# Layer kernel: another order of work in all five queues, fp32 scores for the first batch, a last output tile summed in two steps

## The chip, the core and the metric

The kernel runs on one core of one Trainium2 chip. The metric is the device time of one execution in microseconds, the median of several runs. A core has a TensorE (PE; its weight loads are listed as PEld), a VectorE (DVE), a ScalarE (ACT), a GpSimd (POOL) and a SyncE (SP) that here only issues DMAs; each works through a queue of its own in order, and the queues meet at semaphores.

## The reference

```python
xn = layernorm(x)                                   # x: (2, 1024, 128), eps 1e-5
# attention branch, one head of width 128
q = relu(xn @ Wq + bq); k = relu(xn @ Wk + bk); v = relu(xn @ Wv + bv)
e = q @ k.T / sqrt(128) - 10000 * causal
attn = softmax(e); a = relu((attn @ v) @ Wo + bo)
# feed-forward branch; fq = fp4 quantise and dequantise in blocks of 16 along the last axis
gate = fq(xn) @ fq(w_gate).T; up = fq(xn) @ fq(w_up).T      # inner width 352
h = silu(gate) * up
f = fq(h) @ fq(w_down).T
out = x + a + f
```

## The kernel before

The 2048 rows are 16 tiles of 128 rows, in four chunks of four tiles; a batch has eight tiles. x, the weights and all intermediate results stay in SBUF. Every engine's queue is one list of calls written out by hand; that order, and not a loop, sets what follows what.

Per chunk c: the rows are normalised (`layer_norm`), turned (`xnT`), multiplied to `kT`, `qT`, `vT`, and `vo` is v times Wo. For the feed-forward part the chunk is quantised (`max_x`, `block_scales`, `block_inverse` on VectorE, `normalise` on GpSimd, `magic` on ScalarE, `add_magic` and `take_magic` on VectorE, `dequantise` on GpSimd) and turned (`xqT`). The three feed-forward weights go through the same steps once.

Per attention place p (tile `order[p]`, with 1 to 8 key tiles): `score(p)` on TensorE, `row_max(p)` on VectorE, `exp(p)` on ScalarE, `turn_p` and its copy `empty_p`, `attend(p)` and its copy `empty_z`. There is one scores bank, so `score(p)` waits for `exp(p-1)`. Places 0 to 7 are the first batch, with 1 to 8 key tiles; place 15 is tile 9, with two.

Per feed-forward tile j: `gate_up(j)`, `tanh(j)`, `gate_h`, `up_h`, `max_h`, scales and inverse, `normalise(h)`, `magic`, `add_magic`, `take_magic`, `dequantise(h)`, `turn_h(j)` with its copy `empty_h`, `down(j)`, and `add_ffn(j)`, which adds x. `gate_up(j)` waits for `up_h(j-1)`. `add_out(t)` on GpSimd adds the two branches, and SyncE sends the tile out.

All TensorE results other than scores, gate and up pass through three shared banks in the order of the list `fills`: a fill waits until the fill three places before it has been copied out.

A product that must be accurate is either one fp32 product, for which TensorE runs two passes, or it is split (`split_product`, lines 946 to 948): both operands are cut into a high and a low part and three single passes are summed. ScalarE writes the high part (`high`), GpSimd the low part (`low_qk`, `low_weights`, `low_xq`). Scores are split from place `split_scores_from` on, where a half has at least two key tiles; gate and up always are.

The reciprocal root of the variance comes from a ScalarE root and three further VectorE steps for the first span of tiles (`root_spans`), and from twelve small VectorE steps for the others.

At the end every compute engine runs `redo_all`: it loads a flag (line 335), branches on it (line 336), and, where the scores could be too large, computes the attention anew. With this data the branch skips that code. SyncE waits for all outputs to land.

Of the kernel before, what the change touches and what calls it, by code (L numbers as in the profile page):

```python
# [21 lines left out]
ALU = mybir.AluOpType  # L22
ACT = mybir.ActivationFunctionType
# [6 lines left out]
P = 128  # L30
# [18 lines left out]
def layer_kernel(nc, x, wq, bq, wk, bk, wv, bv, wo, bo, w_gate, w_up, w_down, out):  # L49
# [19 lines left out]
    split_scores_from = 4  # L69
# [7 lines left out]
    def halves(p):  # L77
# [26 lines left out]
        ("w", 0), ("w", 1), ("w", 2), ("x", 0), ("x", 1), ("h", 0), ("x", 2), ("h", 1), ("x", 3), ("h", 2),  # L104
# [22 lines left out]
    root_spans = [0]  # L127
# [4 lines left out]
    act_norms = [2, 3, 4, 5, 6, 7, 8, 9, 10, 11, 12, 13, 14, 15]  # L132
    dve_norms = [0, 1]

    with ExitStack() as ctx:
# [22 lines left out]
        xq_high, xq_low = sb("xq_high", [P, tiles * P], F32R), sb("xq_low", [P, tiles * P], F32R)  # L158
        q_high, q_low = sb("q_high", [P, tiles * P], F32R), sb("q_low", [P, tiles * P], F32R)
# [51 lines left out]
        high_done = sem("high_done")  # L211
        xq_low_done = sem("xq_low_done")
# [33 lines left out]
        dve_out_done = sem("dve_out_done")  # L246
        ones_ready = sem("ones_ready")
# [101 lines left out]
        def _(sp):  # L349
# [28 lines left out]
        def _(pool):  # L378
# [61 lines left out]

            def low_part(low, full, high, key, done):
# [16 lines left out]

            def low_weights(n, key):
# [16 lines left out]
            low_qk("k", 1); dequantise(h_quant, 0); low_qk("q", 1); low_qk("k", 2); low_qk("q", 2)
            dequantise(x_quant, 2); low_xq(1); add_out(0); normalise(h_quant, 1); normalise(x_quant, 3); low_xq(2)
            normalise(h_quant, 2); dequantise(h_quant, 1); low_qk("q", 3); dequantise(x_quant, 3)
            normalise(h_quant, 3); dequantise(h_quant, 2); low_qk("k", 3); normalise(h_quant, 4)
            dequantise(h_quant, 3); add_out(1); normalise(h_quant, 5); dequantise(h_quant, 4)  # L480
            dequantise(h_quant, 5); add_out(2); normalise(h_quant, 6); add_out(3); dequantise(h_quant, 6)
            add_out(4); normalise(h_quant, 7); low_xq(3); add_out(5); normalise(h_quant, 8); dequantise(h_quant, 7)
# [654 lines left out]
```

## Time and profile before

| | |
|---|---|
| median of 3 runs | 110.64 us (110.45 to 110.65) |
| the profiled execution | 110.14 us, of which its span is 108.3 us |
| TensorE busy | 97.0 us, 90% of the span |
| VectorE busy | 87.6 us, 81% |
| ScalarE busy | 79.4 us, 73% |
| GpSimd busy | 62.2 us, 57% |
| mean granted TensorE clock | 0.996 of full speed |

The times of the trace count from the start of the span; the 1.84 us between span and execution time lie around it. Busy shares are means over stages. Matmuls are pipelined, so the start of the next one, not the listed duration, says how long one holds the engine.

### The profile page before, as it was taken

Reading aid. Unit: us, or ns where it says so; the run is one execution under the profiler, and the core shown is the slowest. Engines: PE = TensorE matmul, PEld = TensorE weight load, DVE = VectorE, ACT = ScalarE, POOL = GpSimd, SP = SyncE. Lnnn points to the kernel's source line nnn. Section 1 sums busy time; section 2 is a strip of 40 time slices with the busy share of each in tenths; the row PEclk is TensorE's granted clock in tenths of the full one; section 3 lists DMA queues with packets and bytes.
Section 4 is the critical chain, followed back from the end, with each engine's and each line's share of the span. In section 5 each row is a group of like instructions: output and inputs, shape, how many; then the busy total and the mean of one; then the engine's idle time right before and its main releaser. Section 6 shows DMA issues by size and latency. Waiting matters only on the chain.

```text
span 108.3 us, 2237 instructions
## 1 busy us (share of the span) xinstructions
PE 97.0 (90%) x682; PEld 84.2 (78%) x682; DVE 87.6 (81%) x291; ACT 79.4 (73%) x188; POOL 62.2 (57%) x94
## 2 busy tenths in 40 slices
PE   0994997966999999999999999999999999999930
PEld 0793464556684998688989998998999999999920
DVE  1399988897999799979899699969999499998310
ACT  0568798799999999889838749757755677866710
POOL 6007879823369998987945729851661507333340
PEclk9999999999999999999999999999999999999998
DMA  1991000000000000000000011000010000000120
GB/s 39 333 284 53 3 0 0 6 0 3 0 0 0 0 0 24 6 0 3 0 20 7 21 32 30 24 0 24 6 48 0 0 0 15 16 0 3 48 80 26
DMA packets 6493, 3.12 MB, mean 29 GB/s; under 512 B 912, under 2 KB 6480, under 8 KB 6480
## 3 DMA queue, kind: packets, MB, share of 16 engines
q1 hardware_dynamic: 5568, 2.43, 7.9%
q10 hardware_dynamic: 912, 0.54, 1.6%
q8 instruction: 6, 0.10, 0.4%
q14 instruction: 7, 0.06, 0.2%
HBM read 1.92 MB, written 1.05 MB: 27 GB/s over the span
## 4 chain that ended last, share of the span: by engine, by line
PE 86%; ACT 5%; POOL 3%; issue 1%; DVE 1%; POOLq 1%; ACTq 0%
PE shared L937 15%; PE shared L1040 14%; PE shared L1055 10%; PE shared L968 9%; PE gate L977 6%; PE shared L961 4%; PE scores L946 3%; PE scores L948 3%; PE scores L947 3%; PE scores L945 3%; PE gate L946 3%; PE up L946 2%; PE up L947 2%; PE gate L948 2%; PE up L948 2%; PE gate L947 2%
## 5 line engine op out<-in xcount | busy, mean ns | idle before, releaser
L433 POOL TENSOR_TENSOR h_q<-h_round,h_stat 128x352 f32<-128x352 f32 x15 | 12.0, 802 | 18.7 <-DVE h_round L739 18.6
L1040 PE MATMUL shared<-v_wo,p_T 128*128 128x128 f32 x144 | 18.6, 276 | 0.0
L1040 PEld LDWEIGHTS shared<-v_wo,p_T 128*128 128x128 f32 x144 | 17.4, 192 | 0.6 <-ACT p_T L505 0.4
L505 ACT ACTIVATE p_T<-shared 128x512 f32<-128x512 f32 (+3 forms) x24 | 11.7, 495 | 4.6 <-PE shared L937 4.6
L774 DVE TENSOR_REDUCE neg_max<-scores 128x1 f32<-128x128 f32 (+7 forms) x16 | 12.0, 747 | 1.9 <-PE scores L1010 1.7
L1055 PE MATMUL shared<-w_T,h_T 128*128 128x128 f32 (+1 forms) x96 | 13.1, 276 | 0.0
L425 POOL TENSOR_TENSOR h_norm<-h_sb,h_stat 128x352 f32<-128x352 f32 x15 | 11.8, 788 | 2.2 <-DVE h_stat L727 2.1
L581 ACT ACTIVATE p_sb<-scores,neg_max 128x128 f32<-128x128 f32 (+7 forms) x16 | 11.8, 740 | 1.0 <-DVE neg_max L774 0.8
L1055 PEld LDWEIGHTS shared<-w_T,h_T 128*128 128x128 f32 (+1 forms) x96 | 11.9, 191 | 0.1
L574 ACT ACTIVATE tanh_g<-gate 128x352 f32<-128x352 f32 x16 | 7.4, 465 | 6.1 <-PE up L948 6.0
L937 PE MATMUL shared<-ident,p_sb 128*128 128x128 f32 x72 | 11.4, 273 | 0.0
L808 DVE SCALAR_TENSOR_TENSOR gated<-tanh_g,gate 128x352 f32<-128x352 f32 x16 | 8.3, 518 | 3.6 <-ACT tanh_g L574 3.3
L439 POOL TENSOR_TENSOR z_sb<-z_sb,x_ffn 128x128 f32<-128x128 f32 x16 | 7.3, 458 | 6.2 <-DVE x_ffn L780 3.6
L505 ACT ACTIVATE h_T<-shared 128x384 f32<-128x384 f32 x16 | 7.6, 490 | 3.0 <-PE shared L937 3.0
L937 PEld LDWEIGHTS shared<-ident,p_sb 128*128 128x128 f32 x72 | 8.5, 141 | 0.8 <-ACT z_sb L505 0.3
L734 DVE SCALAR_TENSOR_TENSOR h_round<-magic_bank,h_norm 128x352 f32<-128x352 f32 x16 | 8.3, 518 | 0.5 <-ACT magic_bank L513 0.3
L946 PE MATMUL gate<-w_high,xq_low 128*128 128x352 f32 x16 | 7.2, 449 | 1.6 <-POOL xq_low L447 1.6
L977 PE MATMUL gate<-ident,ident_bf 128*128 128x256 bf16 x42 | 6.2, 316 | 2.5 <-POOL mask L417 2.5
L660 DVE TENSOR_REDUCE h_amax<-h_sb 128x22 f32<-128x352 f32 x16 | 8.2, 513 | 0.1
L815 DVE TENSOR_TENSOR h_sb<-up,gated 128x352 f32<-128x352 f32 x16 | 8.1, 506 | 0.2
L739 DVE SCALAR_TENSOR_TENSOR h_round<-magic_bank,h_round 128x352 f32<-128x352 f32 x16 | 8.1, 505 | 0.0
L513 ACT ACTIVATE magic_bank<-h_norm 128x352 fp32r<-128x352 f32 x16 | 7.6, 472 | 0.7 <-POOL h_norm L425 0.5
(134 smaller groups left out, 270.8 us busy)
## 6 DMA issues: line engine op xcount, KB each, us to landing
x_sb<-in_L_attn_x_dram SPq DMA_DIRECT2D x4, 256.0 KB, 3.6
out_dram<-z_sb SPq DMA_DIRECT2D x16, 64.0 KB, 1.5
w_raw<-in_L_ffn_w_down_dram ACTq DMA_DIRECT2D x1, 176.0 KB, 4.0
w_raw<-in_L_ffn_w_gate_dram ACTq DMA_DIRECT2D x1, 128.0 KB, 3.5
w_raw<-in_L_ffn_w_up_dram ACTq DMA_DIRECT2D x1, 128.0 KB, 4.0
wq_sb<-in_L_attn_Wq_dram SPq DMA_DIRECT2D x1, 64.0 KB, 3.6
wk_sb<-in_L_attn_Wk_dram SPq DMA_DIRECT2D x1, 64.0 KB, 3.8
wv_sb<-in_L_attn_Wv_dram SPq DMA_DIRECT2D x1, 64.0 KB, 3.9
```

The source lines that it names most:

```text
L425: pool.tensor_tensor(by_block(q.norm[j]), by_block(q.src[j]), spread(q.stat[j][2], n), ALU.mult).then_inc(q.normed_done, 1)
L433: pool.tensor_tensor(by_block(q.q[j]), by_block(q.rounded[j]), spread(q.stat[j][3], n), ALU.mult).then_inc(q.quantised_done, 1)
L505: act.activation(dst, shared[n % 3][:, src], func, **kw).then_inc(bank_copied, 1)
L581: act.activation(p_sb[:, p % 2, :width], scores[:, :width], ACT.Exp, bias=neg_max[:, p:p + 1], scale=1.0, accum_out=row_sum[:, p:p + 1]).t ...
L734: dve.scalar_tensor_tensor(q.rounded[j], q.magic[j].bitcast(F32), LEAST, q.norm[j], ALU.max, ALU.add).then_inc(q.sum_done, 1)
L774: dve.tensor_reduce(neg_max[:, i:i + 1], scores[:, :keys_of(i) * P], AX.X, ALU.max, negate=True).then_inc(max_done, 1)
L937: last = pe.transpose(out_bank[:, k * P:(k + 1) * P], src[:, k * P:(k + 1) * P], ident[:, :])
L946: pe.matmul(dst, a_low, b_high, start=True, stop=False)
L968: pe.matmul(bank((kind, c))[:, :], w[:, :], xn_T[:, c % 2, :], start=True, stop=True).then_inc(bank_filled, 1)
L977: pe.matmul(gate[:, :2 * P], ident_bf[:, :], ident[:, :].bitcast(BF16), start=True, stop=True)
L1040: mm = pe.matmul(z_bank[:, :d], p_T[:, p % 2, k * P:(k + 1) * P], v_wo[:, order[p] // per_batch * per_batch + k, :], start=(k == 0), stop= ...
L1055: mm = pe.matmul(down_bank[:, :d], h_T[:rows, j % 2, k * P:(k + 1) * P], w_T[:rows, 2, k * P:(k + 1) * P], start=(k == 0), stop=(k == k_pa ...
```

## The change

Four things change. First, all five queues get another order. VectorE takes the statistics of tiles 0 to 7 ahead of everything else, with one aggregation call per tile, and finishes the reciprocal root of tiles 0 to 7 before most of the weight work; tiles 4 to 7 use the ScalarE root as well, and VectorE normalises tiles 0 to 3 (before: 0 and 1). TensorE does `xnT`, `qT`, `kT`, `vT` and `vo` of chunk 1, `score(4)` and `attend(3)` before `gate_up(0)`. Second, scores are split from place 8 on (before: place 4), so that the high and low parts of k of chunks 0 and 1 and of q of chunk 1 fall away; the low parts of the gate and up weights move from GpSimd to VectorE. Third, for tile 15 GpSimd adds x to the attention result early (`add_x`), and VectorE adds the down product to that at the end (`add_down`); TensorE ends with `attend(15)`, `down(14)`, `down(15)` where it ended with `down(15)`, `attend(15)`. An `add_ffn(15)` stays behind it for the redo code alone. Fourth, `redo_all` waits for all output sums before it loads the flag. Two waits are added on ScalarE ahead of `xnT` and `vT` copies, and one in the redo code.

```diff
-    split_scores_from = 4
+    split_scores_from = 8
...
-    highs = [("kT", 0), ("wgT", 0), ("wuT", 0), ("kT", 1), ("qT", 1), ("kT", 2), ("qT", 2), ("qT", 3), ("kT", 3)]
+    highs = [("wgT", 0), ("wuT", 0), ("kT", 2), ("qT", 2), ("kT", 3), ("qT", 3)]
     lows = []
-    pool_lows = [("k", 0), ("k", 1), ("q", 1), ("k", 2), ("q", 2), ("q", 3), ("k", 3)]
+    pool_lows = [("k", 2), ("q", 2), ("k", 3), ("q", 3)]
...
+    fused_outs = [15]
...
+    out_order = [0, 1, 2, 3, 4, 6, 5, 7, 8, 11, 12, 10, 13, 9, 14, 15]
...
-    root_spans = [0]
+    root_spans = [0, 1]
...
-    act_norms = [2, 3, 4, 5, 6, 7, 8, 9, 10, 11, 12, 13, 14, 15]
-    dve_norms = [0, 1]
+    act_norms = [4, 5, 6, 7, 8, 9, 10, 11, 12, 13, 14, 15]
+    dve_norms = [0, 1, 2, 3]
...
         def redo_all(engine, program):
-
+            if pool_outs:
+                engine.wait_ge(out_done, len(pool_outs))
+            if dve_outs:
+                engine.wait_ge(dve_out_done, len(dve_outs))
+            if fused_outs:
+                engine.wait_ge(fused_out_done, len(fused_outs))
             engine.wait_ge(bound_steps, 5)
...
+            def add_x(t):
+                pool.wait_ge(bank_copied, copy_place[("z", order.index(t))] + 1)
+                pool.tensor_tensor(z_sb[:, t, :], z_sb[:, t, :], x_sb[:, t, :], ALU.add).then_inc(x_added, 1)
...
+            add_out(11); dequantise(h_quant, 14); add_out(12); add_out(10); add_out(13); add_out(9); add_out(14)
...
+            take_root(0); take_root(1); load_exp_table(); empty_gram(); scale_bias(); layer_norm(4)
+            empty_qkv("xnT", 0); layer_norm(5); layer_norm(6); layer_norm(7); magic(w_quant, 0); empty_bound()
+            empty_qkv("kT", 0); empty_qkv("qT", 0); empty_qkv("xnT", 1); magic(w_quant, 1); empty_qkv("vT", 0)
+            exp(0); empty_qkv("qT", 1); empty_qkv("kT", 1); empty_p(0, 0); magic(x_quant, 0); exp(1); empty_w(1)
+            empty_w(0); high("wgT", 0); empty_p(1, 0); exp(2); high("wuT", 0); empty_z(0); empty_qkv("vT", 1)
+            magic(w_quant, 2); empty_z(1); empty_p(2, 0); exp(3); empty_z(2); empty_xq(0); empty_p(3, 0)
+            magic(x_quant, 1); empty_w(2); exp(4); empty_z(3); tanh(0); layer_norm(8); layer_norm(9); layer_norm(10)
...
+            def add_down(j):
+                n = place[("down", j)]
+                dve.wait_ge(bank_filled, n + 1)
+                dve.wait_ge(x_added, fused_outs.index(j) + 1)
+                dve.tensor_tensor(z_sb[:, j, :], shared[n % 3][:, :d], z_sb[:, j, :], ALU.add).then_inc(fused_out_done, 1)
...
+            def low_weights(n, key):
+                dve.wait_ge(high_done, highs.index((key, 0)) + 1)
+                dve.tensor_tensor(w_low[:, n, :], w_T[:, n, :], w_high[:, n, :].bitcast(F32),
+                                  ALU.subtract).then_inc(w_low_done, 1)
...
+            mean_and_variance(4); mean_and_variance(5); mean_and_variance(6); rstd_step(0, 0); mean_and_variance(7)
+            weight_max(0); rstd_step(0, 1); rstd_step(1, 0); rstd_step(0, 2); rstd_step(1, 1); rstd_step(0, 3)
+            block_scales(w_quant, 0); rstd_step(0, 4); tile_stats(8); rstd_finish(0); rstd_step(1, 2); layer_norm(0)
+            layer_norm(1); rstd_step(1, 3); layer_norm(2); rstd_step(1, 4); layer_norm(3); rstd_finish(1)
+            weight_max(1); block_inverse(w_quant, 0); block_scales(w_quant, 1); max_x(0); block_inverse(w_quant, 1)
+            block_scales(x_quant, 0); weight_max(2); block_inverse(x_quant, 0); block_scales(w_quant, 2); max_x(1)
+            add_magic(w_quant, 0); block_inverse(w_quant, 2); take_magic(w_quant, 0); tile_stats(9); tile_stats(10)
+            tile_stats(11); row_max(0); tile_stats(12); add_magic(w_quant, 1); tile_stats(13); invert_sum(0)
...
+            row_max(15); add_ffn(12); add_magic(h_quant, 15); invert_sum(15); take_magic(h_quant, 15)
+            dequantise(h_quant, 15); add_ffn(13); add_ffn(14); add_down(15); add_ffn(15)
...
+            fill_qkv("xnT", 1); fill_qkv("vT", 0); score(0); fill_qkv("qT", 1); fill_qkv("kT", 1); turn_p(0, 0)
+            score(1); fill_qkv("vo", 0); fill_weights("wuT", 1); fill_weights("wgT", 0); score(2); turn_p(1, 0)
+            attend(0); fill_qkv("vT", 1); attend(1); score(3); turn_p(2, 0); fill_qkv("vo", 1); attend(2)
+            fill_xq(0); turn_p(3, 0); score(4); fill_weights("wdT", 2); attend(3); gate_up(0); score(5)
...
+            attend(12); turn_h(13); turn_p(14, 0); turn_p(13, 1); score(15); down(12); attend(13); turn_h(14)
+            attend(14); turn_p(15, 0); down(13); turn_h(15); attend(15); down(14); down(15)
```

## Rows read from the trace of the kernel before

**Rows 1.** Two stretches: length; busy PE, PEld, DVE, ACT, POOL; granted clock; DMA.

```profile
7.84:26.20 18.36, 14.09 (x83) 9.75 (x82) 16.27 (x82) 15.67 (x43) 12.64 (x19) 1.00 0.05 14
27.07:103.70 76.63, 76.63 (x559) 69.27 (x557) 66.92 (x189) 59.25 (x137) 46.89 (x59) 1.00 0.04 12
```

**Rows 2.** Front, in time order: start, us, engine, line, operation, [idle before].

```profile
9.76 0.66 PE L937 MATMUL shared<-ident,xn 128*128 128x128 f32 x4 [1.48 <-ACT xn L545]
...
22.77 0.60 ACT L504 ACTIVATE xq_high<-shared 128x512 fp32r<-128x512 f32 x1
...
23.24 0.61 ACT L505 ACTIVATE xq_T<-shared 128x512 f32<-128x512 f32 x1
...
23.93 1.26 POOL L447 TENSOR_TENSOR xq_low<-xq_T,xq_high 128x512 fp32r<-128x512 f32 x1 [2.04 <-ACT xq_T L505]
23.97 1.28 ACT L545 ACTIVATE xn<-x_sb,neg_mean_rstd,rstd 128x128 f32<-128x128 f32 x3
...
25.34 0.40 PE L946 MATMUL gate<-w_high,xq_low 128*128 128x352 f32 x1 [1.64 <-POOL xq_low L447]
...
26.22 0.32 PE L948 MATMUL up<-w_high,xq_high 128*128 128x352 f32 x1
...
27.07 0.52 DVE L808 SCALAR_TENSOR_TENSOR gated<-tanh_g,gate 128x352 f32<-128x352 f32 x1
```

**Rows 3.** Chain that ended last, in order of time: start, us, engine, line.

```profile
31.05 0.86 PE shared L968 x2
...
37.56 0.23 PE scores L946
...
61.42 0.44 PE shared L937 x4
```

**Rows 4.** VectorE groups, shapes apart: count, busy us, mean ns, idle before.

```profile
L788 DVE TENSOR_TENSOR v_wo<-shared,bo_all 128x512 f32<-128x512 f32 x4 | 2.8, 690 | 1.2 <-PE shared L961 1.1
L734 DVE SCALAR_TENSOR_TENSOR x_norm<-magic_bank,x_norm 128x512 f32<-128x512 f32 x4 | 2.8, 688 | 0.5 <-ACT magic_bank L513 0.5
...
L727 DVE RECIPROCAL x_stat<-x_stat 128x32 f32<-128x32 f32 x4 | 1.4, 345 | 0.0
L722 DVE TENSOR_SCALAR x_stat<-x_stat 128x32 f32<-128x32 f32 x4 | 1.3, 334 | 0.0
...
L774 DVE TENSOR_REDUCE neg_max<-scores 128x1 f32<-128x640 f32 x2 | 1.6, 820 | 0.1
```

**Rows 5.** Last microseconds, in time order.

```profile
103.11 0.66 PE L1040 MATMUL shared<-v_wo,p_T 128*128 128x128 f32 x4
103.31 0.29 DVE L780 TENSOR_TENSOR x_ffn<-shared,x_sb 128x128 f32<-128x128 f32 x1 [0.71 <-PE shared L1055]
103.74 1.01 POOL L439 TENSOR_TENSOR z_sb<-z_sb,x_ffn 128x128 f32<-128x128 f32 x2 [0.52 <-DVE x_ffn L780]
103.86 0.37 ACT L505 ACTIVATE z_sb<-shared,row_inv 128x128 f32<-128x128 f32 x1 [0.86 <-PE shared L1040]
```

**Rows 6.** SyncE's queue, last two output issues.

```profile
104.22 0.34 SPq L374 DMA_DIRECT2D out_dram<-z_sb  x1
...
104.78 1.88 SPq L374 DMA_DIRECT2D out_dram<-z_sb  x1
```

**Rows 7.** Output DMAs, issue to landing, windows 99:100 and 104:105.

```profile
DMA to landing us min/median/max: 1.5/1.5/1.5
...
DMA to landing us min/median/max: 3.0/3.1/3.1
```

**Rows 8.** Lines 335, 336 and 135: count, ns minimum/median/maximum, first to last start.

```profile
L335 DVEq TENSOR_LOAD <-scores_safe x1: 601/601/601, 103.3 to 103.3; - x1
...
L336 PEldq COMPARE_BRANCH  x1: 347/347/347, 103.6 to 103.6; - x1
...
L135 PEldq DRAIN  x1: 71/71/71, 104.0 to 104.0; - x1
```

**Rows 9.** DMA queues in window 104.65:104.70: packets, MB, share of 16 engines.

```profile
q8 instruction: 1, 0.02, 200.6%
```

More of the change, by code:

```diff
@@ L81, in layer_kernel @@
     fills = [
[12 rows of a table removed]
[11 rows of a table added]
+        ("down", 13), ("hT", 15), ("z", 15), ("down", 14), ("down", 15),
     ]
@@ L476, in _ @@
[L476 to L480, printed above, removed]
@@ L517, in empty_qkv @@
                 if kind == "xnT":
-                    empty(("xnT", c), xn_T[:, c % 2, :])
+                    if c >= 2:
+                        act.wait_ge(bank_filled, max(place[(k, c - 2)] for k in ("qT", "kT", "vT")) + 1)
+                    empty(("xnT", c), xn_T[:, c % 2, :], high=xn_high[:, c % 2, :] if c in split_qkv else None)
                 if kind == "qT":
@@ L621, in _ @@
-            empty_h(0); layer_norm(13); layer_norm(14); layer_norm(15); empty_xq(1); exp(4); tanh(3)
-            empty_qkv("xnT", 3); empty_xq(2); empty_p(4, 0); magic(h_quant, 1); empty_qkv("vT", 3); exp(5)
-            empty_qkv("qT", 3); magic(x_quant, 3); high("qT", 3); empty_p(5, 1); empty_p(5, 0); tanh(4)
-            empty_p(4, 1); magic(h_quant, 2); empty_h(1); empty_qkv("kT", 3); exp(6); high("kT", 3)
-            magic(h_quant, 3); empty_z(4); empty_z(5); tanh(5); empty_p(6, 1); empty_p(6, 0); magic(h_quant, 4)
@@ new lines, in _ @@
+            magic(x_quant, 1); empty_w(2); exp(4); empty_z(3); tanh(0); layer_norm(8); layer_norm(9); layer_norm(10)
+            layer_norm(11); empty_p(4, 1); empty_p(4, 0); layer_norm(12); tanh(1); empty_qkv("xnT", 2); exp(5)
+            empty_z(4); layer_norm(13); layer_norm(14); layer_norm(15); magic(x_quant, 2); tanh(2); empty_xq(1)
+            empty_qkv("kT", 2); empty_qkv("vT", 2); high("kT", 2); empty_qkv("xnT", 3); tanh(3); empty_p(5, 0)
+            exp(6); magic(h_quant, 0); empty_qkv("qT", 2); high("qT", 2); empty_qkv("vT", 3); magic(h_quant, 1)
@@ new lines, in _ @@
+            empty_p(6, 1); empty_xq(2); tanh(4); empty_qkv("kT", 3); empty_h(0); high("kT", 3); magic(h_quant, 2)
+            empty_p(6, 0); exp(7); empty_p(5, 1); tanh(5); magic(x_quant, 3); empty_h(1); empty_qkv("qT", 3)
+            empty_z(5); high("qT", 3); magic(h_quant, 3); empty_z(6); tanh(6); magic(h_quant, 4); empty_h(2)
+            empty_p(7, 1); exp(8); empty_p(7, 0); magic(h_quant, 5); empty_h(3); tanh(7); empty_h(4); exp(9)
+            magic(h_quant, 6); empty_z(7); empty_h(5); empty_p(9, 0); tanh(8); empty_p(8, 0); magic(h_quant, 7)
@@ L637, in act_tile @@
+            empty_h(12); empty_z(12); empty_h(13); empty_p(14, 0); empty_p(13, 1); magic(h_quant, 15); exp(15)
+            empty_z(13); empty_h(14); empty_z(14); empty_p(15, 0); empty_h(15); empty_z(15)
             def act_tile(batch, t, n):
@@ L880, in _ @@
-            gate_h(15); up_h(15); max_h(15); block_scales(h_quant, 15); add_magic(h_quant, 14)
-            block_inverse(h_quant, 15); take_magic(h_quant, 14); normalise(h_quant, 15); row_max(14); add_ffn(12)
-            add_magic(h_quant, 15); add_ffn(13); take_magic(h_quant, 15); invert_sum(14); dequantise(h_quant, 15)
-            row_max(15); invert_sum(15); add_ffn(14); add_ffn(15)
+            tile_stats(0); tile_stats(1); tile_stats(2); tile_stats(3); tile_stats(4); tile_stats(5); tile_stats(6)
@@ new lines, in _ @@
+            max_x(3); add_magic(x_quant, 2); gate_h(2); block_scales(x_quant, 3); up_h(2); block_inverse(x_quant, 3)
+            max_h(2); row_max(6); take_magic(x_quant, 2); gate_h(3); up_h(3); max_h(3); invert_sum(6)
+            add_magic(h_quant, 0); add_bo(2); take_magic(h_quant, 0); row_max(7); block_scales(h_quant, 2)
+            add_magic(h_quant, 1); block_inverse(h_quant, 2); take_magic(h_quant, 1); gate_h(4); add_bo(3); up_h(4)
+            add_magic(h_quant, 2); add_ffn(0); take_magic(h_quant, 2); max_h(4); block_scales(h_quant, 3)
@@ L1079, in _ @@
-            fill_qkv("vo", 1); fill_qkv("kT", 2); fill_qkv("vT", 2); fill_qkv("qT", 2); gate_up(2)
-            fill_qkv("vo", 2); turn_h(0); score(4); fill_xq(1); down(0); gate_up(3); fill_qkv("xnT", 3); fill_xq(2)
-            turn_p(4, 0); score(5); fill_qkv("vT", 3); fill_qkv("qT", 3); gate_up(4); fill_qkv("vo", 3)
-            turn_p(5, 1); turn_p(5, 0); score(6); turn_p(4, 1); turn_h(1); fill_qkv("kT", 3); attend(4); attend(5)
-            gate_up(5); turn_p(6, 1); turn_p(6, 0); down(1); score(7); gate_up(6); turn_h(2); turn_h(3); attend(6)
@@ new lines, in _ @@
+            turn_h(0); fill_qkv("vo", 3); turn_p(6, 0); down(0); turn_p(5, 1); gate_up(5); turn_h(1)
+            fill_qkv("qT", 3); attend(5); attend(6); gate_up(6); down(1); turn_h(2); turn_p(7, 1); score(8)
+            turn_p(7, 0); turn_h(3); down(2); score(9); gate_up(7); turn_h(4); down(3); attend(7); turn_h(5)
+            turn_p(9, 0); gate_up(8); turn_p(8, 0); score(10); attend(8); attend(9); gate_up(9); turn_h(6)
+            fill_xq(3); down(4); score(11); turn_p(10, 1); gate_up(10); turn_p(10, 0); down(5); down(6); score(12)
```

196 lines of the change are left out of this document (99 added, 97 removed), and 23 rows, old and new, of the table fills.

## The prediction

> **What bounds the kernel now.** I read the granted clock and the busy shares first, then the chain of waits, then the front and the tail in order of time. The clock is at its upper level (2.4 GHz, 1.00) in both stretches of [rows 1], so nothing here is a matter of clock. From 27.07 to 103.70 TensorE has no idle time at all, 76.63 of 76.63 us, while VectorE is busy for 66.92 of them [rows 1]. In that long middle only fewer or cheaper TensorE passes, or work pulled out of it to the front, can move the end.
>
> The front is different. After its warm-up, at 7.84, TensorE is busy for 14.09 of 18.36 us [rows 1], and even that flatters it, since listed durations include pipeline tails. It waits 1.48 us for the normalised rows of chunk 0 and 1.64 us for the low part of `xqT`, which GpSimd needs 1.26 us to write [rows 2]; in between it stalls for the ScalarE and VectorE steps of softmax. Meanwhile VectorE is busy for 16.27 and ScalarE for 15.67 us [rows 1]: the front is a place where three queues are nearly full and TensorE is short of independent work.
>
> The tail is the third place. The last pass of `attend(15)` is issued by 103.55 (its four passes start at 103.11 and hold TensorE 0.11 us each [rows 3, 5]); I call this point P. The span ends at 108.3, P + 4.75. What a reader should see in between: copy and sum are over about P + 1.2, at 104.75 [rows 5], but the last output issue takes 1.88 us where the one before took 0.34 [rows 6], and the last two outputs land after 3.0 to 3.1 us where an earlier one lands after 1.5 [rows 7]. In the same moment, at 104.65, a single instruction load begins, whose share, 200.6% of a 0.05 us window times 16 engines, is 1.6 us on one DMA engine [rows 9]. It comes about 1.05 us after TensorE has taken the branch of `redo_all`, at 103.6 [rows 8].
>
> **Part one: fp32 scores for places 4 to 7.** A plain fp32 product of 512 columns holds TensorE 0.86 us, a split one three passes of 0.23, 0.69 us [rows 3]. The loss is 0.17 us per 512 columns. The four places have five halves of 512, one of 384 and one of 256 (halves of 128 were plain already): 0.85 + 0.13 + 0.09 = 1.07 us more on TensorE. What falls away, three high parts on ScalarE and three low parts on GpSimd (about the 1.26 us of the `xq` low part each [rows 2]), is off TensorE. This relieves queues, and by itself is a loss of 1.07 us.
>
> **Part two: the front.** TensorE's new queue puts ahead of `gate_up(0)` what stood behind it: `xnT` of chunk 1 (four passes, 0.44), its q, k and v (3 x 0.86), `vo` (eight passes, 0.88), `attend(3)` (eight, 0.88) and `score(4)` (0.91 as split: 3 x 0.23 and two of 0.11) [rows 3], together 5.69 us. When does `gate_up(0)` end? Before, its last pass started at 26.22 and held the engine 0.16 (0.23 by 352 of 512 columns), so 26.38 [rows 2, 3].
>
> In the new order the ScalarE queue decides. VectorE now takes eight statistics and eight aggregations first, but normalises tiles 0 to 3 itself; I count the rows ready at about 9.5 instead of 9.7. The reordering of the statistics thus gives only 0.2 us, and `tile_stats(8)`, which now stands ahead of `rstd_finish(0)` and waits for the third load, can take that back. From 9.6 ScalarE has, up to `tanh(0)`: four normalisations at 0.43, six copies of 512 columns at 0.47 and six with bias and Relu at 0.6 [rows 2], and some 23 narrower operations, 8.4 us by their width. That is 16.5 us. To it come waits: 0.7 us at `magic(w,1)`, which now needs `take_magic(w,0)` behind a long row of VectorE work; 1.2 us over `exp(1)` to `exp(3)`, whose `row_max` queues behind statistics, `add_bo` (0.69) and the 0.69 us halves of the quantiser [rows 4]; 0.75 us at `empty_z(2)`, behind `add_bo(1)`; 0.85 us of small ones. Sum 9.6 + 16.5 + 3.5 = 29.6 for the end of `gate_up(0)`. TensorE's own count is close: 7.84 + 14.09 + 5.69 + 0.17 + 1.48 = 29.3 [rows 1, 2]. The bounds: 26.1 with no wait at all, 33.1 with the waits doubled.
>
> Behind `gate_up(0)` TensorE had 103.55 - 26.38 = 77.17 us. It now has 77.17 - 5.69, and 0.90 more for places 5 to 7: 72.38. To that I add 0.4 us near the end, where `turn_h(15)` has 7.66 us of passes between it and `gate_up(15)`, and VectorE's chain for tile 15 needs about 8. P would be 29.6 + 72.38 + 0.4 = 102.4, 1.2 earlier.
>
> VectorE gives another count. Its first `gate_h` moves from 27.07 to about 30.2, the tanh of 0.5 us behind `gate_up(0)`. Behind it no longer stand `row_max(4)` (0.82), `add_bo(1)` (0.69), both halves of the quantiser for chunk 1 (2 x 0.69), its scales (2 x 0.33) and inverse (0.35): 3.90 of the 66.92 us [rows 1, 4]. With the same idle time up to the end of the last `add_ffn` (103.60 - 27.07 - 66.92 = 9.6) it would end at 30.2 + 63.0 + 9.6 = 102.8, 0.8 earlier. I take 0.9, nearer to VectorE's, since its queue is the harder one to fill. The ends are those of the 26.1 and 33.1 above: 4.7 earlier and 2.3 later. The two low parts of weights that VectorE takes over (under 0.69 each [rows 4]) lie ahead of the first `gate_h`, in the walk. GpSimd loses about 5.9 us of low parts; it is not on the path, so this is worth nothing, and the cover for that is TensorE's full middle.
>
> **Part three: the tail.** Before: P to the copy of z 0.31, the copy 0.37, the sum on GpSimd to 104.75, the issue at 104.78, P + 1.23 [rows 5, 6]. After: P is the end of `down(15)`, VectorE starts 0.2 behind it as before (103.31 behind passes that ended at 103.11) and takes 0.29 [rows 5], so tile 15 is summed at P + 0.5. But SyncE's queue has tile 14 ahead of it. `add_out(9)` ends at about P - 0.1, `add_out(14)` takes 0.46 behind it (half of the pair's 1.01), the issue of tile 14 goes from P + 0.40 to P + 0.74 at 0.34, that of 15 to P + 1.09 [rows 5, 6]. With a landing of 1.5 [rows 7] from P + 0.75, and the 0.4 us that lie between the last landing (104.78 + 3.1) and 108.3, the span ends at P + 2.65 instead of P + 4.75: 2.1 us.
>
> That needs the instruction load to stay clear. The engines now take the flag only at P + 0.5, 0.60 for it [rows 8], the branch at P + 1.1, and if the load follows the branch by 0.65 (VectorE's branch) to 1.05 (TensorE's), it starts at P + 1.75 to P + 2.15. Tile 15's data should move 0.8 to 1.2 us behind its issue, P + 1.55 to P + 1.95. It is near. If one DMA engine is blocked for the 1.6 us, landing comes at about P + 4.2 and the gain is 0.1 us. I take 2.1, because issue and most data precede the load, and keep 0.1 as the other end.
>
> **Sum.** 110.14 (span 108.3 and 1.84 around it) - 0.9 - 2.1 = 107.1 for a profiled execution. The median of the runs shown, 110.64, is 0.5 above the profiled one, so I forecast 107.6.
>
> **Rivals.** (1) The tail stall only moves: the instruction load meets the last output again. For it speaks how close the times are, against it the 0.4 us by which the last issue now leads the engines' branch. Gain 0.9 + 0.1: 109.1 profiled, 109.6. (2) Slower: VectorE becomes the bound. It starts the feed-forward tiles 3.1 us later and its idle time in the middle may not be TensorE's doing, but that of the chain `gate_h` to `dequantise` itself. If from its first `gate_h` it needs the same 76.5 us as before (27.07 to 103.60), the end moves by 3.1, less 2.1 in the tail: 111.1, or 111.6. It decides from 75.5 us on, where front and tail cancel. Against it: 66.92 of 76.63 busy, and 3.90 fewer. (3) The engines are held by the code behind the branch: then flag, branch and load would end at P + 3.3 to P + 3.75 and the span at P + 3.7 or so; gain 0.9 + 1.05, 108.2, or 108.7. Against it: TensorE's drain came at 104.0, right behind its branch [rows 8]. The Trainium skill (Runtime: NRT & Kernel Launch, Instruction fetch mechanics) states that a taken branch to a page outside the window must fetch it before execution can go on; by that rule (3) would hold, and the drain of this trace does not agree. (4) The front loses as much as the tail gives, no measurable change.
>
> **How the numbers follow.** Forecast 0.50; rival 1 0.27; rival 2 0.15; rival 3 0.04; rival 4 0.04. A measurement of this kernel can tell about 0.2% from no change. Faster: 0.50 + 0.25 + 0.04 = 0.79; the same: 0.04 + 0.02 of rival 1 = 0.06; slower 0.15. The range, 106.3 to 110.5, reaches from a front of 2.2 us instead of 0.9 to the weak half of rival 1; above it lies rival 2, below it a front with hardly a wait. The forecast by itself ranges from 106.3 to 108.8.
>
> **What would show it.** TensorE idle between 7.84 and the end of `gate_up(0)` falls, and that end is near 29.6; TensorE full from there; plain score passes of 0.43 each for places 4 to 7; the last issue on SyncE back at 0.34 us, last landing near 1.5, and the span's end 2.65 behind the last `down` pass. Wrong would be: an end of `gate_up(0)` beyond 31, TensorE waits for `h_sb` in the middle, or again a last issue or landing of twice the usual.

## The result, and the profile after

| | before | after |
|---|---|---|
| median | 110.55 us (109.86 to 110.65, 4 runs) | 105.86 us (105.77 to 105.90, 4 runs) |
| profiled execution, its span | 110.14 us, 108.3 us | 105.90 us, 104.1 us |
| P, the end of TensorE's last pass | 103.55 | 101.24 |
| from P to the end of the span | 4.75 us | 2.86 us |

The ratio is 0.9588, interval 0.9548 to 0.9628: faster by 4.1%, about 4.7 us. The prediction had the direction, but its 107.6 us, and the lower end of its range, 106.3, were too slow. The ratios leave out the executions in a slower state of the chip, as one of 107.56 us in experiment 12.

The busy times of the page, engine by engine, say little: TensorE has not less work.

```profile
PE 98.4 (95%) x675; PEld 84.0 (81%) x675; DVE 86.2 (83%) x289; ACT 77.9 (75%) x184; POOL 56.9 (55%) x89
```

The two stretches say it. Of after, from the first transposes of `xnT` to the end of `gate_up(0)`, and from there to P (columns as in [rows 1]):

```profile
9.78:28.94 19.16, 18.64 (x113) 13.67 (x111) 17.34 (x67) 18.01 (x48) 10.63 (x15) 1.00 0.01 2
28.94:101.24 72.30, 72.30 (x526) 64.87 (x525) 62.92 (x184) 56.30 (x130) 43.77 (x58) 1.00 0.04 13
```

The same two of before, cut at its own points:

```profile
9.76:26.38 16.62, 13.82 (x80) 9.66 (x81) 14.53 (x69) 14.41 (x37) 11.70 (x18) 1.00 0.01 2
26.38:103.55 77.17, 77.17 (x564) 69.94 (x562) 67.52 (x191) 59.86 (x139) 46.89 (x59) 1.00 0.04 11
```

Both profiled executions begin the transposes at the same moment, 9.76 and 9.78. From there TensorE is busy for 90.99 us before (13.82 + 77.17) and for 90.94 after. What is gone is idle time, all of it in the front: 2.80 us before (16.62 - 13.82), 0.52 after, a difference of 2.28. P comes 2.31 earlier. Since the plain scores add 1.07 us of passes, equal busy times also say that some 1.1 us listed as busy before (an estimate) were short stalls between passes, and that these are gone too. TensorE's waits name what was removed (us in total, times, longest); first after:

```profile
PE gate L1033 <- POOL mask L436: 2.5, 1, 2.5
PE shared L1024 <- ACT xn_T L537: 0.5, 1, 0.5
```

and before, without the one ahead of the warm-up, which both have:

```profile
PE gate L946 <- POOL xq_low L447: 1.6, 1, 1.6
PE shared L937 <- ACT xn L545: 1.5, 1, 1.5
PE scores L945 <- ACT p_sb L581: 0.6, 1, 0.6
PE shared L937 <- POOL x_norm L433: 0.3, 1, 0.3
PE shared L961 <- ACT v_T L505: 0.2, 1, 0.2
```

(The 1.5 us for `xn` lie ahead of 9.76, so are not in the 2.80.) The tail of after answers to [rows 5, 6]: TensorE's twelve passes of `down(14)` and `down(15)`, VectorE's last sum, SyncE's last two issues:

```profile
99.90 1.50 PE L1111 MATMUL shared<-w_T,h_T 128*128 128x128 f32 x12
101.44 0.29 DVE L822 TENSOR_TENSOR z_sb<-shared,z_sb 128x128 f32<-128x128 f32 x1 [0.38 <-PE shared L1111]
...
101.68 0.34 SPq L393 DMA_DIRECT2D out_dram<-z_sb  x1
...
102.07 0.43 SPq L393 DMA_DIRECT2D out_dram<-z_sb  x1
```

The last issue takes 0.43 us, not 1.88 [rows 6], and lands in 1.7, not 3.0 to 3.1 [rows 7]. The branches and drains, which answer to [rows 8], and the instruction load of [rows 9] (window 103.4 to 103.5):

```profile
L353 PEldq COMPARE_BRANCH  x1: 353/353/353, 102.4 to 102.4; - x1
...
L139 PEldq DRAIN  x1: 78/78/78, 102.8 to 102.8; - x1
...
q8 instruction: 1, 0.02, 75.5%
```

The load still follows TensorE's branch by 1.0 us, but when it comes the output data have moved.

### The profile page after: what moved, and what is told of

It is laid out like the page before. It is cut to its first block, busy times and chain, and to the rows that moved or that the text cites. A ratio compares the mean times of both kernels' runs of the same rounds, so it can differ in the third digit from the quotient of the medians.

```text
span 104.1 us, 2218 instructions
## 1 busy us (share of the span) xinstructions
PE 98.4 (95%) x675; PEld 84.0 (81%) x675; DVE 86.2 (83%) x289; ACT 77.9 (75%) x184; POOL 56.9 (55%) x89
## 4 chain that ended last, share of the span: by engine, by line
PE 89%; ACT 5%; issue 2%; POOL 1%; DVE 0%; POOLq 0%; DVEq 0%
PE shared L986 16%; PE shared L1096 15%; PE shared L1111 10%; PE shared L1024 9%; PE gate L1033 7%; PE scores L994 6%; PE gate L995 3%; PE shared L1010 3%; PE gate L996 2%; PE up L997 2%; PE up L995 2%; PE up L996 2%; PE gate L997 2%; PE scores L995 2%; PE scores L996 2%
## 5 line engine op out<-in xcount | busy, mean ns | idle before, releaser
L1033 PE MATMUL gate<-ident,ident_bf 128*128 128x256 bf16 x42 | 7.8, 372 | 2.5 <-POOL mask L436 2.5
L994 PE MATMUL scores<-k_T,q_T 128*128 128x512 f32 (+3 forms) x28 | 9.8, 456 | 0.0
L537 ACT ACTIVATE z_sb<-shared,row_inv 128x128 f32<-128x128 f32 x16 | 5.9, 367 | 4.8 <-PE shared L1096 4.8
L1033 PEld LDWEIGHTS gate<-ident,ident_bf 128*128 128x128 bf16 x42 | 5.5, 134 | 4.3 <-POOL mask L436 2.5
```

The lines of the kernel that those rows point to most:

```text
L537: act.activation(dst, shared[n % 3][:, src], func, **kw).then_inc(bank_copied, 1)
L994: return pe.matmul(dst, a, b, start=True, stop=stop)
L1033: pe.matmul(gate[:, :2 * P], ident_bf[:, :], ident[:, :].bitcast(BF16), start=True, stop=True)
```

## The experiments

Each ratio is to the kernel before on the same chip, with its 95% interval; 1% is 1.1 us. In "more" and "less" a variant of after is compared with after by ratio. A diff shows what the kernel differs in from the one it is made of.

**The tail.** 1: the flag behind the sums, alone, in the kernel before.

```diff
+            engine.wait_ge(out_done, len(pool_outs))
             engine.wait_ge(bound_steps, 5)
```

> The kernel before, with one line more: every engine waits for all output sums before it loads the flag. Nothing else moves. Theory (the instruction load that follows the branch blocks the last outputs): the branches come behind 104.75, the load behind 105.4 or so, the last two issues take 0.34 us and land after 1.5, and the time falls by 1.5 to 1.9 us, to about 108.7. Rival (the last issue is slow for a reason of SyncE's own queue or of four outputs in a row): the issue still takes about 1.9 us and the time stays at 110.1 to 110.6.

Measured: 109.11 us, 0.9874 [0.9818, 0.9929], 1.4 us less. Its last two issues, and its branch:

```profile
L374 SPq DMA_DIRECT2D out_dram<-z_sb x2: 340/340/341, 104.4 to 105.0; - x2
...
DMA to landing us min/median/max: 1.5/1.5/1.5
...
L336 PEldq COMPARE_BRANCH  x1: 355/355/355, 105.6 to 105.6; - x1
```

2: the last tile summed in two steps, alone, in the kernel before (flag early). 3: the same with the late flag.

```diff
-        ("z", 14), ("down", 14), ("pT0", 15), ("down", 15), ("z", 15),
+        ("z", 14), ("pT0", 15), ("down", 14), ("z", 15), ("down", 15),
...
+    fused_outs = [15]
...
-            turn_p(14, 0); score(15); turn_h(14); turn_h(15); attend(14); down(14); turn_p(15, 0); down(15)
-            attend(15)
+            turn_p(14, 0); score(15); turn_h(14); turn_h(15); attend(14); turn_p(15, 0); down(14); attend(15)
+            down(15)
```

> The kernel before, with the last tile's sum alone: x added early, down(15) as TensorE's last fill, its product added by VectorE; the flag is loaded where it was. Theory (load against outputs): TensorE still branches about 0.1 us behind its last pass, the load starts about 1.05 us later and meets the last output, so the gain is the shorter chain at most, 0 to 0.6 us, 109.8 to 110.4. Rival (the shorter chain is what pays): 1.5 us or more, below 109.0.

> The kernel before with both, the fused last tile and the late flag: the whole tail of the changed kernel on the old front and middle. Theory: span end 2.7 to 2.9 us behind TensorE's last pass instead of 4.75, 1.9 to 2.1 us less, about 108.4; the rest of the change, some 2.3 to 2.6 us, is then front and middle. Rival (the tail gives little by itself): 109.5 or more, and the front and middle hold nearly all of the 4.7.

Measured: 2 gives 110.44, 0.9981 [0.9946, 1.0016]; 3 gives 109.71, 0.9935 [0.9895, 0.9975], a miss, as by the medians less than the flag alone (the two intervals overlap). In 2 the stall stays (of the last two issues one takes 1332 ns). In both, TensorE now waits for the exponential of place 15; in 3:

```profile
102.96 0.44 PE L956 MATMUL shared<-ident,p_sb 128*128 128x128 f32 x2 [0.48 <-ACT p_sb L593]
```

So in the old order this part costs more than it gives: in 3 the last pass starts 78.8 us behind the first of `gate_up(0)`, in 1 78.2, while from P to the end it takes 3.0 us against 3.1. 4: after, without the waits ahead of the flag.

```diff
-            if pool_outs:
-                engine.wait_ge(out_done, len(pool_outs))
...
-            if fused_outs:
-                engine.wait_ge(fused_out_done, len(fused_outs))
```

> The changed kernel without the wait of the flag. Theory (load against outputs): TensorE takes its branch about 0.6 us behind its last pass, the load starts about 1.05 us later, P + 1.6, while the last output's data move from P + 1.3 to P + 1.7: a near miss or a partial hit, 106.0 to 107.6, above all a longer landing of the last output. Rival (the late flag has no part in the gain): 105.8 to 105.9, the last landing at 1.6 us as with the wait.

Measured: 106.88, 0.9655 [0.9606, 0.9704], 0.7% or some 0.7 to 1.0 us more; in its profile the tail is 3.65 us against 2.86. Its last two issues (first and last start 101.4 and 101.8):

```profile
L387 SPq DMA_DIRECT2D out_dram<-z_sb x2: 341/770/1200, 101.4 to 101.8; - x2
...
DMA to landing us min/median/max: 2.4/2.4/2.4
...
L347 PEldq COMPARE_BRANCH  x1: 353/353/353, 100.6 to 100.6; - x1
```

14: after, with tile 15 summed on GpSimd as the other tiles are.

```diff
-    pool_outs = [0, 1, 2, 3, 4, 6, 5, 7, 8, 11, 12, 10, 13, 9, 14]
+    pool_outs = [0, 1, 2, 3, 4, 6, 5, 7, 8, 11, 12, 10, 13, 9, 14, 15]
...
-    fused_outs = [15]
+    fused_outs = []
```

> The changed kernel with tile 15 summed as the others are: add_ffn on VectorE, add_out as GpSimd's last sum; the flag still waits. Theory: one GpSimd sum of 0.45 us and a hop more behind TensorE's last pass, 0.4 to 0.6 us longer, 106.3 to 106.5. Rival (SyncE's queue hides it): under 0.2 us.

Measured: 105.75, 0.9582 [0.9540, 0.9624]: no loss, a miss. In its profile the tail is 3.04 us, 0.18 more than after's; the median does not show it. The flag is nearly all of the tail's gain.

**Which engine sets the end.** 5: after, with six reductions of 0.68 us more on VectorE in the middle, their results unused. 6: after, with one more pass of 352 columns per feed-forward tile on TensorE, which the next pass overwrites.

```diff
-            add_magic(h_quant, 2); add_ffn(0); take_magic(h_quant, 2); max_h(4); block_scales(h_quant, 3)
+            add_magic(h_quant, 2); add_ffn(0); take_magic(h_quant, 2); pad(0); max_h(4); block_scales(h_quant, 3)
...
+                for _ in range(1):
+                    pe.matmul(gate[:, :inner], tile_cols(xq_high, j), w_high[:, 0, :inner], start=True, stop=True)
```

> The changed kernel with six reductions of 128x512 more on VectorE (0.69 us each, results not used), one behind take_magic of tiles 2, 4, 6, 8, 10 and 12: 4.1 us more work in the 72.3 us in which VectorE was busy for 62.9. Theory (TensorE's passes set the end of the middle, VectorE follows with slack): 0 to 1.2 us longer, 105.9 to 107.1. Rival (VectorE's queue sets it, as the prediction weighed in when it took 0.9 us and not TensorE's 1.2): about 4 us longer, 109.5 or more.

> The changed kernel with one more pass of 352 columns ahead of each of the 16 gate products (0.16 us each, overwritten at once): 2.6 us more for TensorE. Theory (TensorE's passes set the end): 2.3 to 2.6 us longer, 108.2 to 108.5. Rival (VectorE sets it): under 0.8 us.

Measured: 5 gives 105.92, 0.9598 [0.9531, 0.9665], no change: the six reductions take 4.1 us by their own rows, VectorE's busy time grows by 2.6 (88.8 us against 86.2), and TensorE's stretch from the end of `gate_up(0)` to P goes from 72.30 to 72.47. 6 gives 107.96, 0.9768 [0.97, 0.9836], 2.0 us more, under the 2.3 to 2.6 expected, though the interval reaches them; in its profile P is at 103.73, 2.49 later. VectorE is not the bound; TensorE is.

**The scores.** 7: plain products for places 4 to 7, alone, in the kernel before. 10: after, with these scores split again (the high parts on ScalarE and low parts on GpSimd back in the front).

```diff
-    split_scores_from = 4
+    split_scores_from = 8
...
-    highs = [("kT", 0), ("wgT", 0), ("wuT", 0), ("kT", 1), ("qT", 1), ("kT", 2), ("qT", 2), ("qT", 3), ("kT", 3)]
+    highs = [("wgT", 0), ("wuT", 0), ("kT", 2), ("qT", 2), ("qT", 3), ("kT", 3)]
```

> The kernel before with plain fp32 scores for the first batch, its three high and three low parts left out of the ScalarE and GpSimd queues, and nothing else: the prediction's part one alone. Theory: 1.07 us more TensorE passes in a stretch without idle time, 0.8 to 1.1 us longer, about 111.5. Rival (the relief of ScalarE and GpSimd between 30 and 45 us pays for it): 110.6 or less.

> The changed kernel with the split scores of the first batch put back: three high parts on ScalarE (behind high of wuT and behind vT of chunk 1), three low parts on GpSimd ahead of and behind dequantise(x,0), and split products for places 4 to 7. Theory one (plain scores are a loss taken for shorter queues in the front): 1.07 us of passes less, but 1.6 us more on ScalarE and 3.9 us on GpSimd ahead of gate_up(0), which now come last there: 106.2 to 107.5. Rival (they are only a loss): 104.8 to 105.2.

Measured: 7 gives 111.29, 1.0069 [1.0032, 1.0106], 0.8 us more. 10 gives 107.06, 0.9688 [0.9648, 0.9728], 1.1 us more than after: in the new order the dearer product is the cheaper choice. TensorE's new waits in 10:

```profile
PE shared L986 <- ACT z_sb L537: 0.4, 1, 0.4
PE shared L1096 <- ACT p_T L537: 0.4, 1, 0.4
PE scores L995 <- ACT p_sb L622: 0.2, 1, 0.2
PE shared L986 <- POOL x_norm L452: 0.2, 1, 0.2
```

`gate_up(0)` begins at 29.15 instead of 27.90.

**The start of the front.** 8: before, with ScalarE's two normalisations ahead of the squares of the gram product. 9: 1 and 8 together.

```diff
-            take_root(0); load_exp_table(); scale_bias(); empty_gram(); layer_norm(2); layer_norm(3)
+            take_root(0); load_exp_table(); scale_bias(); layer_norm(2); layer_norm(3); empty_gram()
```

> The kernel before with one move on ScalarE: its two normalisations (tiles 2 and 3) ahead of the two squares that wait for TensorE's first product behind the warm-up. Theory (the old front hangs on the end of the warm-up, 7.84 to 8.7 us by when the clock rises, through these squares, and carries that to the end): xn of chunk 0 is ready at about 9.1 whatever the warm-up does, the time falls by 0.5 to 1.2 us, to 109.4 to 110.1, and its runs lie within 0.4 us instead of 1.6. Rival (the spread is made elsewhere): same median and spread as before.

> The kernel before with both small moves, the two normalisations ahead of the squares and the flag behind all sums. Theory (two separate stalls at the two ends of the kernel, which add): 1.1 + 1.4 = 2.5 us less, about 108.1, with a spread under 0.7 us; what then still parts it from the changed kernel, some 2.2 us, is work moved ahead of gate_up(0), less the dearer scores. Rival (they overlap): 108.8 or more.

Measured: 8 gives 109.28, 0.9898 [0.9859, 0.9937], 1.1 us less; 9 gives 108.09, 0.9792 [0.9751, 0.9833], 2.3 less, about the sum. The runs of 8 still lie 1.3 us apart (108.89 to 110.21), where 0.4 was expected. In 8 the normalisations no longer stand behind the wait for the gram product:

```profile
7.96 0.88 ACT L545 ACTIVATE xn<-x_sb,neg_mean_rstd,rstd 128x128 f32<-128x128 f32 x2 [0.37 <-DVE neg_mean_rstd L769]
9.35 0.28 ACT L602 ACTIVATE squares<-shared 128x128 f32<-128x128 f32 x1 [0.51 <-PE shared L1064]
```

and the transposes start at 9.15, right behind a gram product at 8.71, so that a late end of the warm-up still holds them up, now on TensorE itself. In the kernel before (and in 1, 2, 3 and 7) they wait 1.48 us behind it, at whatever time it ends. 11: after, with 20 warm-up passes instead of 36.

```diff
-WARM_UP = 36
+WARM_UP = 20
```

> The changed kernel with 20 in place of 36 warm-up passes. If the two levels of the clock do not change their moment, the warm-up ends at about 5.9, TensorE's first product runs when its weights are there, xnT of chunk 0 starts when VectorE has the rows (9.4 to 9.7) and the squares are off ScalarE's queue sooner: 0 to 0.5 us less, 105.4 to 105.9. Rival: with the gap behind the short warm-up the first products run at the lower level (512 columns at 0.43 us a pass become 0.86) and it is 0.5 to 2 us longer.

Measured: 107.02, 0.9708 [0.9661, 0.9756], 1.3 us more. The first transposes, behind 2.73 us of idle time, take 1.11 us for four instead of 0.60, and the granted clock from there (third column from the end) is 0.50, the lower level:

```profile
9.88 1.11 PE L986 MATMUL shared<-ident,xn 128*128 128x128 f32 x4 [2.73 <-DVE xn L871]
...
9.88:12.00 2.12, 2.12 (x10) 1.72 (x11) 2.12 (x11) 1.46 (x4) 1.27 (x2) 0.50 0.01 4
```

12: after, with twelve VectorE steps for the roots of tiles 4 to 7.

```diff
-    root_spans = [0, 1]
+    root_spans = [0]
```

> The changed kernel with the twelve small VectorE steps for tiles 4 to 7 instead of the ScalarE root and three: seven more steps ahead of the second rstd_finish, about 1.2 us later normalisation of tiles 4 to 7 on ScalarE, which stands ahead of the copy of kT. Theory (the front hangs on ScalarE's queue): 0.8 to 1.3 us longer, 106.7 to 107.2. Rival (hidden, since TensorE has other work by then): under 0.3 us.

Measured: 0.9605 [0.9569, 0.9641], 105.95 to 106.77 us: 0.2 more, within the intervals. That is the rival's price (under 0.3): the longer chain is nearly hidden.

**The work moved to the front.** 13: after, with `vT` and `vo` of chunk 1 (0.86 + 0.88 us) back behind `gate_up(0)`.

```diff
-            attend(0); fill_qkv("vT", 1); attend(1); score(3); turn_p(2, 0); fill_qkv("vo", 1); attend(2)
-            fill_xq(0); turn_p(3, 0); score(4); fill_weights("wdT", 2); attend(3); gate_up(0); score(5)
+            attend(0); attend(1); score(3); turn_p(2, 0); attend(2)
+            fill_xq(0); turn_p(3, 0); score(4); fill_weights("wdT", 2); attend(3); gate_up(0); fill_qkv("vT", 1); score(5); fill_qkv("vo", 1)
```

> The changed kernel with v and vo of chunk 1 (1.75 us of TensorE passes) taken back behind gate_up(0), their ScalarE copy and add_bo(1) with them. Theory (work ahead of gate_up(0) fills waits that TensorE has there anyway, and is saved from the full stretch behind): the waits of the front open again and the time grows by 1.0 to 1.8 us, 106.9 to 107.7. Rival (the order of the front does not matter, what is moved is merely done later): within 0.4 us of 105.9.

Measured: 106.90, 0.9694 [0.9648, 0.974], 1.2 us more. `gate_up(0)` begins only 0.71 earlier (27.19), and TensorE waits for copies of p, which it doesn't in after:

```profile
PE shared L1096 <- ACT p_T L537: 1.1, 2, 0.7
```

Its other wait, 1.0 us for the rows ahead of the first transposes, is not the edit's: it goes with an early end of the warm-up, and 4, which leaves the front as it is, has 0.93 there.

**What sets the front now.** 15: after, with 28 warm-up passes, and six behind the gram product. 16: after, with the statistics of tile 8, which wait for the third load, behind the normalisations. 17: both. 18: 17, and the maximum and scales of the first weight behind the normalisations too.

```diff
-WARM_UP = 36
+WARM_UP = 28
...
-            weight_max(0); rstd_step(0, 1); rstd_step(1, 0); rstd_step(0, 2); rstd_step(1, 1); rstd_step(0, 3)
-            block_scales(w_quant, 0); rstd_step(0, 4); tile_stats(8); rstd_finish(0); rstd_step(1, 2); layer_norm(0)
+            rstd_step(0, 1); rstd_step(1, 0); rstd_step(0, 2); rstd_step(1, 1); rstd_step(0, 3)
+            rstd_step(0, 4); rstd_finish(0); rstd_step(1, 2); layer_norm(0)
...
-            weight_max(1); block_inverse(w_quant, 0); block_scales(w_quant, 1); max_x(0); block_inverse(w_quant, 1)
+            weight_max(0); tile_stats(8); block_scales(w_quant, 0); weight_max(1); block_inverse(w_quant, 0); block_scales(w_quant, 1); max_x(0); block_inverse(w_quant, 1)
...
-            gram(); fill_qkv("xnT", 0); keep_busy(6); sum_bound(); fill_qkv("kT", 0); fill_qkv("qT", 0)
+            gram(); keep_busy(6); fill_qkv("xnT", 0); keep_busy(6); sum_bound(); fill_qkv("kT", 0); fill_qkv("qT", 0)
```

> The changed kernel with 28 warm-up passes ahead of the first product and six behind it, so that the squares come sooner on ScalarE and TensorE has no long gap ahead of xnT of chunk 0. Theory (ScalarE's squares delay the copy of xnT where the clock rises late): 0 to 0.5 us less, 105.4 to 105.9. Rival: the passes themselves now hold xnT up where the clock rises late, 0.1 to 0.6 us longer.

> The kernel after with one call moved: the statistics of tile 8, which wait for the third load of x (0.17 us of idle time on VectorE in the profile of after, 0.52 us in that of the shorter warm-up with six added passes), go behind the normalisations of tiles 0 to 3. The rows would be ready 0.2 to 0.7 us earlier. If the end of the warm-up sets the start of the first transposes in the kernel after (they follow the gram product without idle time, at 9.78), the time stays: 105.6 to 105.9. If the rows set it, 105.2 to 105.5. If ScalarE's queue sets the end of the front, neither this nor an earlier end of the warm-up gives anything.

> The same, with 28 warm-up passes and six more behind the gram product. In the run with these passes alone the first transposes came at 10.02, behind 1.5 us of idle time for VectorE's rows. If start plus TensorE's work sets the end of the front, they now come at 9.3 to 9.5 and the time is 104.8 to 105.2, some 0.5 below that run. If ScalarE's queue, or the chain of the quantiser, sets it, it stays at 105.4 to 105.6.

> The same as the one before, and the maximum and the scales of the first weight go behind the normalisations too (0.45 and 0.25 us on VectorE ahead of them, partly spent in the wait for the root). Rows another 0.2 to 0.5 us earlier. If the start decides: 104.4 to 105.0. If the quantiser's chain (scales, inverse, GpSimd, rounding on ScalarE) is the next limit, it is 0.3 to 0.6 later now and the time is that of the run before, or 0.2 more.

Measured:

| | median | ratio | first transposes | `gate_up(0)` begins |
|---|---|---|---|---|
| after | 105.86 | 0.9588 [0.9548, 0.9628] | 9.78 | 27.90 |
| 15 | 105.47 (105.11 to 106.26) | 0.9564 [0.9514, 0.9613] | 10.02, behind 1.54 us idle | 27.65 |
| 16 | 105.39 (104.94 to 105.84) | 0.9537 [0.9484, 0.9589] | 9.44 | 27.57 |
| 17 | 104.98 (104.83 to 105.23) | 0.9510 [0.9462, 0.9558] | 9.34, behind 0.34 idle | 26.97 |
| 18 | 104.95 (104.88 to 105.06) | 0.9503 [0.9456, 0.9550] | 9.12 | 26.93 |

The two last columns are those of the profiled executions. From the begin of `gate_up(0)` to the end of the span all five take 76.2 to 76.3 us, so the front sets the time. The begin follows the first transposes by 17.63 us in 15 and in 17, and by 17.66 and 17.67 in after and 16 when the 0.46 us are taken off that TensorE waits there for the copy of `xnT`, behind the late squares on ScalarE. So 15 gains although its transposes start later: its squares come sooner and that wait is gone. Up to 17, then, the front is its start plus a fixed 17.6 to 17.7 us.

In 18 it does not. Its transposes start 0.22 us ahead of 17's, but `gate_up(0)` begins only 0.04 earlier. GpSimd starts to normalise the first weight at 10.70 there instead of 10.30, and ScalarE waits for VectorE's rounding of it:

```profile
14.21 0.49 ACT L545 ACTIVATE magic_bank<-w_norm 128x384 fp32r<-128x384 f32 x1 [0.41 <-DVE w_norm L775]
```

This is what that run's second theory said: the quantiser's chain is the next limit. The list of TensorE's waits doesn't show it. It has none left but the one ahead of the warm-up, and counts 0.07 us idle from 9.21 to 27.90:

```profile
9.12 0.64 PE L986 MATMUL shared<-ident,xn 128*128 128x128 f32 x4
...
9.21:27.90 18.69, 18.62 (x111) 13.51 (x111) 17.85 (x71) 17.55 (x45) 10.61 (x15) 1.00 0.01 2
```

17 and 18, equal within what can be told, are the fastest: 0.9 us ahead of after, 5.5 ahead of before.

## Why the prediction was wrong

The forecast was 107.64 (107.14 for a profiled execution, plus 0.5). Measured were 105.86 and 105.90. The 1.78 us between, term by term:

- **Plain scores, right.** 1.07 us more on TensorE was the price; alone in the old order it cost 0.8 (experiment 7).
- **End of `gate_up(0)`, 29.6: too late by 0.66, and that close by luck.** The walk along ScalarE's queue added 3.5 us of waits, but from 9.78 to 28.94 ScalarE was idle for only 1.15 us (19.16 - 18.01): the work that was to come late on VectorE did not, and none of ScalarE's listed waits in that stretch is for VectorE. On the other side it was busy for 18.01 us where 16.5 were counted, and began 0.18 later: 2.35 - 1.51 - 0.18 = 0.66. Nor was ScalarE's the fullest queue, since TensorE was idle for 0.52 us. TensorE's count, 29.3, added its busy time of before to what was moved; that busy time held stalls, as the prediction itself had said of it: from the first transposes it gives 13.82 + 5.69 + 0.17 = 19.68 us, and 18.64 are listed.
- **Behind it, 72.78: too long by 0.48.** Of this 0.40 was a wait for tile 15's chain, which the profile doesn't show: TensorE is busy for 72.30 of 72.30 us.
- **The step that failed is the front's term of the sum: "I take 0.9, nearer to VectorE's, since its queue is the harder one to fill".** It measured 2.31. Of the 1.41 us missing, 0.66 (waits in the front that did not come) and 0.48 are the two above, 0.27 the step from the 1.17 that 29.6 and 72.78 give to the 0.9. Experiment 5 took away its reason: VectorE's idle time in the middle was slack, since six more reductions there cost nothing; VectorE's count, which kept that idle time fixed, measured nothing. Rival 2 falls with it. The range allowed the front 2.2 and named what lies below it, "a front with hardly a wait"; that is what came.
- **"The reordering of the statistics thus gives only 0.2 us": true against the profiled execution alone.** There the transposes start at 9.78 against 9.76. But that execution of before started early; over its runs the start moves with the warm-up's end, through the squares on ScalarE. Experiment 8 prices this at 1.1 us in the old order. In after tiles 0 to 3 are normalised on VectorE and the start does not hang on the gram product's copy. It follows the gram product itself where the warm-up ends late, as in the profile of after, or VectorE's rows where it ends early, as in 4 and 13.
- **So "the median of the runs shown, 110.64, is 0.5 above the profiled one" was no constant.** After's median is 0.04 below its profiled execution: 0.54 of the miss. That the timed runs of before owe their 0.5 to the warm-up is inferred from the five profiles in which the start has that order (the kernel before, 1, 2, 3 and 7), since timed runs leave no trace; in the four of these with the same scores (all but 7) `gate_up(0)` begins 15.6 us behind the transposes, wherever those start from 9.76 to 10.64. With front and tail as measured and the 0.5 kept, the sum would be 106.4, just inside the range; the front's miss and this one together take the result out of it.
- **The tail, 2.1: 1.89.** The mechanism held. The last issue came at P + 0.83 for P + 0.75, its landing took 1.7 for 1.5, and 0.33 followed for 0.4. Rival 1 is refuted here, but was near, as said: with the flag early the stall is back (experiment 4). The sum in two steps, which the step counted as part of this, gives nothing that the median shows (14).
- **Rival 3** is refuted: the drains came 102.5 to 102.8, behind branches of 102.3 to 102.4, and the span ended at P + 2.86, not 3.7. The Trainium skill (Runtime: NRT & Kernel Launch, Instruction fetch mechanics) has a taken branch out of the window wait for its fetch; here the engines reached their drains 0.4 us or more ahead of the loads at 103.3 and 103.4, so by these rows the jump itself did not wait. **Rival 4** falls with the front's 2.31.

Sum: 0.66 + 0.48 + 0.27 - 0.21 (tail) + 0.04 (around the span) + 0.54 = 1.78.

Where the 4.7 us came from is then shown in this measure: the flag gives 0.7 to 1.4 (4, 1). The start tied to the gram product cost 1.1 in the old order (8); the two together are 2.3 (9). The other 2.2, from 9 to after, are in the main TensorE's front filled with work from behind it, net of the dearer scores; 13 shows 1.2 for the 1.74 us of passes that it moves. The profiles of 9 and after part these 2.2: from first transposes to P it is 94.2 us in 9 and 91.46 in after, 2.7 less; the transposes start 0.85 later (9.78 against 8.93), and the tail is some 0.25 shorter. So after does not use all that 8 gained at the start, and 17 takes back about half of it. How the 2.7 divide among the other moved parts was not separated.

## What to carry to other kernels

Where one engine is full for most of the span, look at its idle time in the one stretch where it isn't, and count how much of that the moved work can fill, with the short stalls that its busy time hides; idle time of a second engine in the full stretch can be slack and no second bound, which a few unused instructions on that engine test. Before the difference between a profiled execution and the median is taken over to a changed kernel, ask what varies from run to run and whether the change cuts the path from it to the end. Work that starts an instruction load (a branch at the end) goes behind the last output's sum.

## What the runs showed of the hardware

The moment at which TensorE becomes fast in the warm-up is not fixed. The same 36 passes, without a gap between them, took 5.38 us before and 7.03 after; 5.54, 6.25, 6.21, 5.66 and 6.40 in experiments 1, 2, 3, 7 and 8. The passes of the stretch 6.0 to 7.0, before and after (ns minimum/median/maximum):

```profile
L977 PE MATMUL gate<-ident,ident_bf x11: 272/273/273, 5.8 to 6.9; 128*128 128x256 bf16 x11
```

```profile
L1033 PE MATMUL gate<-ident,ident_bf x7: 421/421/421, 5.6 to 6.9; 128*128 128x256 bf16 x7
```

The granted clock reads 1.00 in both stretches, yet in after the passes come 0.21 us apart (seven starts from 5.6 to 6.9) and in before 0.11 (eleven from 5.8 to 6.9): the lower level and the upper. The spacing falls to 0.11 at about 5.1 before and at about 8.5 in after. The Trainium skill (TensorE: Matmul & The Clock Gate, Part 1: The HAM clock gate) has 106.7 ns from start to start for 128 columns at the lower level, an estimate of 0.21 us for 256; these rows agree with that. So a column that reads 1.00 in the first microseconds is checked against the spacing of the passes.

One instruction load of 1.0 to 1.6 us on one DMA engine, 1.0 to 1.2 us behind TensorE's branch, went with an output's issue of 1.2 to 1.9 us instead of 0.34 and a landing of 2.4 to 3.1 instead of 1.5 (the kernel before, 2 and 4). Experiments 1 and 4 move the load of the flag, the branch and the instruction load together. That it is the instruction load is read from the moments: in before an issue at 104.22 beside GpSimd's load of the flag (104.3 to 104.8) took 0.34 us, and in after one at 102.07 beside all four branches (102.3 to 102.4) took 0.43.
